# Summing a weighted adjacency from f32 edge rows instead of three bf16 parts

## The diff under test

The source and target numbers of the edges are copied to f32 (`idxf`) on GpSimd in place of the split of the weights. Per chunk VectorE builds two f32 matrices: the one-hot of the target and the one-hot of the source times the weight. One f32 product of 128 columns per chunk is summed, and the two additions of partial sums go. The sums' places on TensorE change from 6, 8, 11 and 8 chunks to none, 13, 13 and 7, and one warming product is added behind the last ones.

```diff
-            pool.wait_ge(S["graph_in"], 48)
-            link(pool.tensor_copy(ewb[:, 0, :], ew[:, 0, :]))
-            link(pool.tensor_tensor(ew[:, 1, :], ew[:, 0, :], ewb[:, 0, :], ALU.subtract))
-            link(pool.tensor_copy(ewb[:, 1, :], ew[:, 1, :]))
-            link(pool.tensor_tensor(ew[:, 0, :], ew[:, 1, :], ewb[:, 1, :], ALU.subtract))
-            pool.tensor_copy(ewb[:, 2, :], ew[:, 0, :]).then_inc(s("ew_parts"), 1)
+            pool.wait_ge(S["graph_in"], 32)
+            pool.tensor_copy(idxf[:], idx[:]).then_inc(s("idx_rows"), 1)
...
-                for at in range(20 * n, min(20 * n + 20, 3 * EC)):
-                    e, k = at // 3, at % 3
-                    last_ = nc.vector.tensor_scalar(oh_src[:, 1 + k, e, :], iotab, idxb[:, 1, e:e + 1], ewb[:, k, e:e + 1],
+                for e in range(7 * n, min(7 * n + 7, EC)):
+                    nc.vector.tensor_scalar(dst_rows[:, e, :], iotab, idxf[:, 0, e:e + 1], None, ALU.is_equal)
+                    last_ = nc.vector.tensor_scalar(weighted_rows[:, e, :], iotab, idxf[:, 1, e:e + 1], ew[:, e:e + 1],
                                                     ALU.is_equal, ALU.mult)
...
             link(nc.vector.tensor_tensor(adj2T[:], bank(3, P, P), ident, ALU.add))
-            link(nc.vector.tensor_tensor(adj2T[:], adj2T[:], bank(3, P, 2 * P), ALU.add))
-            link(nc.vector.tensor_tensor(adj2T[:], adj2T[:], bank(3, P, 3 * P), ALU.add))
...
-                    last = mm(bank(3, 3 * P, P), oh_dst[:, e, :], oh_src[:, 1:4, e, :], start=(e == 0), stop=(e == EC - 1))
+                    last = mm(bank(3, P, P), dst_rows[:, e, :], weighted_rows[:, e, :], start=(e == 0), stop=(e == EC - 1))
...
-            pe.wait_ge(s("ew_rows"), 5)
-            sum_edges(range(0, 6))
...
-            sum_edges(range(6, 14))
+            pe.wait_ge(s("ew_rows"), 5)
+            sum_edges(range(0, 13))
...
-            sum_edges(range(14, 25))
+            sum_edges(range(13, 26))
...
-            sum_edges(range(25, EC)).then_inc(s("edges_summed"), 1)
+            sum_edges(range(26, EC)).then_inc(s("edges_summed"), 1)
+            stay_warm(1)
             warm_until(2, "var_ready", 2)
```

More of the change, by code:

```diff
@@ L169, in build @@
         idxb = sb("idxb", [P, 2, EC], BF16)
-        ew = sb("ew", [P, 2, EC])
-        ewb = sb("ewb", [P, 3, EC], BF16)
+        idxf = sb("idxf", [P, 2, EC])
+        ew = sb("ew", [P, EC])
         ps = ctx.enter_context(nc.psum_tensor("ps", [P, 8 * WIN], F32))
@@ L199, in build @@
         oh_dst = scratch[:, 0:n1h].rearrange("p (e n) -> p e n", n=P)
-        oh_src = scratch[:, n1h:5 * n1h].rearrange("p (k e n) -> p k e n", k=4, n=P)
-        iotab = scratch[:, 5 * n1h:5 * n1h + P]
+        oh_src = scratch[:, n1h:2 * n1h].rearrange("p (e n) -> p e n", n=P)
+        dst_rows = scratch[:, 2 * n1h:4 * n1h].bitcast(F32).rearrange("p (e n) -> p e n", n=P)
+        weighted_rows = scratch[:, 4 * n1h:6 * n1h].bitcast(F32).rearrange("p (e n) -> p e n", n=P)
+        iotab = scratch[:, 6 * n1h:6 * n1h + P]
         iotai = slot_part(7, UNIT - P, UNIT).bitcast(I32)
@@ L599, in _ @@
                 act.dma_start(idx[:, n, :], a[name]).then_inc(S["graph_in"], 16)
-            act.dma_start(ew[:, 0, :], a["edge_weight"]).then_inc(S["graph_in"], 16)
+            act.dma_start(ew[:], a["edge_weight"]).then_inc(S["cols_in"], 16)
             act.dma_start(cols[:], a["cols"]).then_inc(S["cols_in"], 16)
@@ L839, in _ @@
             normalise(1, xn, x, "xn_ready")
-            dve.wait_ge(S["graph_in"], 48)
+            dve.wait_ge(S["graph_in"], 32)
             link(nc.vector.tensor_copy(idxb[:], idx[:]))
@@ L845, in _ @@
             part_T(1)
-            for n, dst in ((0, oh_dst), (1, oh_src[:, 0])):
+            for n, dst in ((0, oh_dst), (1, oh_src)):
                 nc.vector.tensor_tensor(dst, iota_rows, idxb[:, n, :].unsqueeze(2).broadcast_to([P, EC, P]),
@@ L928, in _ @@
             link(nc.vector.tensor_scalar(absent[:], absent[:], BIG, -BIG, ALU.mult, ALU.add))
-            dve.wait_ge(S["cols_in"], 16)
+            dve.wait_ge(S["cols_in"], 32)
             head_softmax(0, 0)
@@ L951, in _ @@
             step(2, 0)
-            dve.wait_ge(s("ew_parts"), 1)
+            dve.wait_ge(s("idx_rows"), 1)
             weigh_edges(0)
@@ L1660, in count_edges @@
                 for e in range(EC):
-                    last_ = mm(bank(3, P), oh_dst[:, e, :], oh_src[:, 0, e, :], start=(e == 0), stop=(e == EC - 1))
+                    last_ = mm(bank(3, P), oh_dst[:, e, :], oh_src[:, e, :], start=(e == 0), stop=(e == EC - 1))
                 last_.then_inc(s("counted"), 1)
```

## What the kernel has to compute

```python
def _gcn(x, W, b, row, col, ew):
    x = x @ W
    n = x.shape[0]
    deg = jax.ops.segment_sum(ew, col, num_segments=n) + 1.0
    dinv = jax.lax.rsqrt(deg)
    norm = dinv[row] * ew * dinv[col]
    agg = jax.ops.segment_sum(norm[:, None] * x[row], col, num_segments=n)
    return agg + (dinv * dinv)[:, None] * x + b
```

## Baseline

| what | value |
|---|---|
| time, median of 3 runs | 346.98 us (346.65 to 348.58) |
| profiled execution, own time / span | 349.45 us / 347.4 us |
| busy: PE / VectorE / ScalarE / GpSimd | 97% / 50% / 20% / 11% |
| chain that ended last: PE / VectorE / DMA | 86% / 9% / 3% |
| chunk sums (L1632), 33 of them, from 142.5 to 159.6 us | 2% of the chain |
| building the weighted matrices (L947), VectorE, 62.1 to 134.4 us | 99 x, 22.5 us busy |
| GpSimd's split of the weights (L450 to L454) | 7.5 to 18.2 us |
| PE waits over the whole span, longest ones | 2.1, 2.1, 1.1, 0.4 us; no DMA among them |
| granted clock of PE in 32 to 36 us, behind an idle stretch of 2.1 us | 0.62 |
| granted clock of PE in 182 to 186 us, behind an idle stretch of 1.1 us | 1.00 |
| PE busy in 60 to 128 us (heads 2 to 6) | 68.0 of 68.0 us |
| VectorE's three additions into `adj2T` | 177.48 to 178.40 us |

### Profiler output for the unedited kernel

The page is one execution under the profiler, slowest core; times in us unless marked ns, Lnnn a source line. Parts: engine busy times, 40 slices in busy tenths (PEclk is TensorE's granted clock), DMA queues, the critical chain, the costliest instruction groups (busy, mean ns, idle before and its releaser), DMA issues.

```text
span 347.4 us, 4190 instructions
## 1 busy us (share of the span) xinstructions
PE 336.5 (97%) x1588; PEld 213.9 (62%) x1588; DVE 174.6 (50%) x533; ACT 69.9 (20%) x164; POOL 39.7 (11%) x64
## 2 busy tenths in 40 slices
PE   7997999999999999999989999999999999999997
PEld 3573657575757576566656556576646598966654
DVE  3946253838474746655772483542852501163451
ACT  2011111020202020013120232014314412074020
POOL 4900000020000000223022000021240100000000
PEclk9998999999999999999999999999999999999999
DMA  8999999989884585999999977576717700000001
GB/s 283 428 359 434 430 416 422 417 338 352 303 339 189 210 352 194 422 374 367 366 431 420 361 273 270 171 272 247 272 32 267 286 32 2 0 0 3 0 0 45
DMA packets 12565, 90.18 MB, mean 260 GB/s; under 512 B 2953, under 2 KB 3478, under 8 KB 8578
## 3 DMA queue, kind: packets, MB, share of 16 engines
q1 hardware_dynamic: 10446, 85.02, 62.3%
q0 software_dynamic: 848, 3.61, 3.0%
q10 hardware_dynamic: 1252, 1.29, 1.1%
HBM read 89.53 MB, written 0.39 MB: 259 GB/s over the span
## 4 chain that ended last, share of the span: by engine, by line
PE 86%; DVE 9%; DMA 3%; issue 1%; POOL 1%; ACT 0%; DVEq 0%; POOLq 0%
PE ps L1625 16%; PE ps L1591 13%; PE ps L1561 7%; PE ps L2013 7%; PE ps L1799 5%; PE ps L1818 5%; DMA avec<-in_gat_a 3%; PE ps L1613 3%; DVE ring L847 3%; PE ps L2141 2%; PE ps L1690 2%; PE ps L2125 2%; PE ps L2084 2%; PE ps L1493 2%; PE ps L1932 2%; PE ps L1632 2%
## 5 line engine op out<-in xcount | busy, mean ns | idle before, releaser
L1591 PE MATMUL ps<-ring,xT 128*128 128x512 f32 (+1 forms) x168 | 58.3, 497 | 0.0
L1625 PE MATMUL ps<-ring,h 128*128 128x512 f32 (+1 forms) x168 | 55.6, 486 | 0.0
L1625 PEld LDWEIGHTS ps<-ring,h 128*128 128x128 f32 x168 | 31.2, 190 | 21.9 <-issue 20.1
L1591 PEld LDWEIGHTS ps<-ring,xT 128*128 128x128 f32 x168 | 31.4, 195 | 21.0 <-issue 18.8
L855 DVE CUSTOM_DVE_ANT_0 g<-h,avec 128x768 f32<-128x768 f32 x8 | 7.7, 958 | 37.9 <-ACT h L547 26.5
L547 ACT ACTIVATE h<-ps 128x768 f32<-128x768 f32 (+6 forms) x24 | 13.8, 577 | 54.7 <-PE ps L1591 14.9
L1561 PE MATMUL ps<-ring,xT 128*128 128x512 f32 (+1 forms) x72 | 24.1, 488 | 0.1
L947 DVE TENSOR_SCALAR ring<-ring,idxb,ewb 128x128 bf16<-128x128 bf16 x99 | 22.5, 312 | 0.0
L1561 PEld LDWEIGHTS ps<-ring,xT 128*128 128x128 f32 x72 | 13.4, 190 | 9.3 <-issue 8.4
L430 POOL TENSOR_TENSOR rstd<-var,mhalf 128x1 f32<-128x1 f32 x8 | 4.8, 599 | 113.5 <-DVE var L1443 53.4
L2013 PE MATMUL ps<-g,ring 128*128 128x128 f32 x144 | 16.4, 275 | 0.0
(11 more groups left out here) (419 smaller groups left out, 482.8 us busy)
## 6 DMA issues: line engine op xcount, KB each, us to landing
ring<-in_gat_w SPq DMA_DIRECT2D x14, 2304.0 KB, 11.0
avec<-in_gat_a SPq DMA_DIRECT2D x9, 768.0 KB, 9.9
ring<-in_l_w SPq DMA_DIRECT2D x3, 2304.0 KB, 21.3
ring<-in_gat_w SPq DMA_DIRECT2D x6, 384.0 KB, 6.2
ring<-in_gat_w SPq DMA_DIRECT2D x2, 1152.0 KB, 11.5
ring<-in_l_w SPq DMA_DIRECT2D x2, 1152.0 KB, 12.9
ring<-in_l1f_w1a SPq DMA_DIRECT2D x1, 2304.0 KB, 12.8
ring<-in_l1f_w1b SPq DMA_DIRECT2D x1, 2304.0 KB, 10.2
```

The source lines that it names most:

```text
L1591: last = mm(ps[:, at + lo:at + hi], xT[:, c, :], w[:, c, lo:hi], start=(c == 0), stop=(c == C - 1))
L1625: last = mm(ps[:, 4 * WIN + lo:4 * WIN + hi], h2[:, par * D + c * P:par * D + (c + 1) * P], w[:, c, lo:hi], start=(n == 0 and c == 0), sto ...
```

## Timing with the edit

Run time went up by 0.75%.

The changed kernel takes 349.21 us (median of 9 runs, 348.68 to 350.42), the kernel before 346.65 us on the same chip. The ratio is 1.0075 with a 95% interval from 1.0059 to 1.0091, so the loss is 2.56 us (2.0 to 3.2). One run of the kernel before, of 580.4 us, is left out of the ratio.

The account below looks back on a forecast made before the run. The prediction took TensorE to set the pace around the last attention and summed 1.60 + 1.11 + 0.48 - 0.05 = 3.1 us of loss. It forecast 350.1 us, with a range from 348.7 to 351.4 us.

Parts of the forecast that it names:

- The price of a sum: On TensorE, one chunk sum was to go from 0.163 to 0.223 us, and thirty-three sums from 5.4 to 7.4 us.
- moving these six wins nothing: Ahead of head 7's next product: the moved sums' 0.97 us returns as idle time, the product starting at most 0.05 us earlier.
- The turn of the attention: On TensorE in the last attention: 13 sums for 11 ahead of it, 2.90 against 1.79 us, 1.11 us more.
- the sums and the warming product behind the last product: Behind the product with the attention: seven sums, 1.56 against 1.30 us, plus a warming product of 0.22 us; 0.48 us more.
- The term that was too large: Ahead of the score row: 13 sums for 8, 2.90 against 1.30 us, so 1.60 us later.
- The savings that are off the path: A third of VectorE's weighing, GpSimd's split and two additions beside a product are saved, but off the path that sets the time.
- The clock: TensorE's clock was to stay at 1.00 despite a new idle stretch of about 1 us.
- The way to a time that is not slower: f32 chunks take one pass, as transposes do: 33 sums take 3.7 us, fit the old places, and the time is 347.2 us.

## Looking back

### Why the prediction was right, and where its sum was off

**The main cause.** The changed kernel is slower, 349.21 against 346.65 us, because TensorE sets the time around the last attention, the f32 sums take it longer there, and six of the sums were moved out of a wait in which they had cost nothing. This stretch, from head 7's last aggregation to the next layer's transposes, grew from 20.26 to 23.23 us. With the f32 sums in the old places it took 21.76 us and the kernel 348.22; with the bf16 sums in the new places 21.23 us and 348.12 (the kernel before: 347.04 beside both). So 0.97 of the 2.97 us come from the places and 2.0 from the price. With 14 of the 33 f32 sums left out and all else kept it took 20.28 us, and the loss was gone (346.32 us).

**The price of a sum** was forecast as 0.223 us from other f32 products of 128 by 128, and measured as 2.90 / 13 = 0.223, against 0.163 for a bf16 product of 384 columns. One matrix in place of three parts is no saving here. A third of the columns costs 1.37 times as much. The Trainium skill ("FP8 and Floating Point Precision", TensorE Precision Notes) says that a true f32 product takes four passes through the array; an estimate from that, four times 128 columns to 384, is 1.33, and the trace agrees to within 3%. What is called a pass in the prediction and ahead of it is one of the two records that an f32 product leaves in the trace; how many passes a record holds, no run shows.

**The places.** In the new ones the price is paid in full: 33 x 0.061 = 2.0 us, the difference between 23.23 and 21.23. In the old ones it cost 1.50: of the six sums' extra 0.37 us, 0.3 fell into the wait for head 7's ELU and the gap behind it, and of the eight sums' extra 0.48 us, 0.2 into the wait for the score row. That moving these six wins nothing was forecast rightly: TensorE now idles 1.0 us there, and the next product starts 3.59 in place of 3.61 us behind the aggregation. The turn of the attention was forecast to come 1.11 us later, and does; the sums and the warming product behind the last product were put at 0.48 us, and took 0.48.

**The term that was too large** is the one ahead of the score row: thirteen f32 sums for eight bf16 ones, 2.90 - 1.30 = 1.60 us, was counted in full. It measured 1.40. The eight sums had not filled that place: the score row still waited for VectorE's attention score and took 0.32 us in the chain, and 0.11 after.

**What stays open is the start.** The forecast of 350.1 us added 3.1 to 346.98, the median of three runs; added to the 346.65 of nine runs it gives 349.8, and 349.21 was measured. Around the last attention 2.97 us were lost, in the whole kernel 2.56 (2.0 to 3.2), so the 0.4 us between them lie within the interval. The profiled executions show 0.27 us of it near the start, where head 0's aggregation begins at 25.11 in place of 25.38 us. The prediction says nothing of the one wait that the change removes there, VectorE's for the load of the edge weights (0.37 us). But it did not set this path: VectorE's copy of TensorE's first transposes started 0.14 us behind the fourth of them in both kernels, and the six took 1.48 us before and 0.94 after. With that wait alone removed the aggregation started at 25.16 us, but there the transposes took 0.93 us as well. Only with the bf16 sums in the new places, where the weights landed 0.5 us later, did the copy follow the cast that waits for them within 0.04 us, some 0.1 us later than its transposes allowed. The Trainium skill ("PSUM — Partial Sum Buffer", Engine vs sequencer instructions) says that VectorE's queue is strictly first in, first out; the trace agrees there: an operation that TensorE does not need held back one that it does.

By device time, too, it stays open. The four kernels without that wait (the changed one, the one with the f32 sums in the old places, the one with 14 sums left out, the one with only the wait removed) did 0.3 to 0.7 us better than their stretch around the last attention alone would have it, and the one with bf16 sums in the new places, which keeps it, lost just as much as its stretch, 0.97 us; but each of these differences lies within its interval, and the kernel with only the wait removed gave a ratio of 0.9992 (0.9970 to 1.0013).

**The savings that are off the path** were called so rightly. VectorE needs two operations of 0.280 and 0.341 us per chunk in place of three of 0.312, but TensorE is busy for 68.0 of the 68.0 us of heads 2 to 6 in both traces. Without the two additions VectorE idles 0.74 us, and its statistics still start 0.02 us behind TensorE's product, as before.

**The clock** stayed at 1.00 behind the new hole of 1.0 us, as forecast. The way to a time that is not slower, f32 sums in one pass, is refuted by 0.223 us a sum, in two records each.

### What to carry to other kernels

Price a sum by its datatype and its columns in the trace, not by the number of matrices: three bf16 parts side by side were cheaper here than one f32 matrix. Work that fills a wait is free only in that wait, so moving it costs its whole length in the new place; measure how much of each wait is still open before counting an overrun. Before a removed wait is credited with an earlier start, look whether the operations that it is said to have held back were waiting for something else, and whether TensorE ran at the same pace in both traces.

### What the runs showed of the hardware that was not expected

GpSimd's split before shows what VectorE's long operation does to it: the same cast of 128 x 33 values takes 0.22 us once and 4.54 us when it runs beside VectorE's comparison of 4.55 us.

```profile
7.51 0.22 POOL L450 CAST ewb<-ew 128x33 bf16<-128x33 f32 x1
7.82 0.25 POOL L451 TENSOR_TENSOR ew<-ew,ewb 128x33 f32<-128x33 f32 x1
8.13 4.54 POOL L452 CAST ewb<-ew 128x33 bf16<-128x33 f32 x1
```

The Trainium skill ("SBUF — State Buffer", SBUF: two separate sides) describes a port pair that VectorE and GpSimd share and that one of them holds for a whole instruction; the two lengths agree with that. In the kernel whose weights are not awaited on VectorE the first of these casts, 0.22 us before, started beside the comparison and took 4.18 us. Nothing on the path waited for it.

The idle stretches differ in what follows them. TensorE's wait for a late load near 31 us was 2.1 us long in the profiled execution before, and the granted clock of 32 to 36 us was 0.62. In the kernel with f32 sums in the old places the same wait was 1.6 us, and the clock of 31 to 35 us was 1.00.

At the start of the kernel TensorE is slower for a while, and the profile's clock column does not show it. Its first warming products of 512 columns start 0.427 us apart, and later ones 0.216 us apart: the lower and the higher of its two levels, 1.2 and 2.4 GHz, while the column reads 1.00 over both. The rise came at different times: in the kernel with 14 sums left out before 5.2 us, while in the kernel before the transposes still started 0.213 us apart up to 7.6 us. Nothing that TensorE executes until then differs between the kernels. Whether the rise comes late by chance or with the kernel, six traces do not show; it was late in the two kernels that await the weights on VectorE.
